# 16-head attentions: where VectorE multiplies the outputs, and which scores ScalarE reads straight from PSUM

**Profile.** The page is one execution under the profiler, slowest core; times in us unless marked ns, Lnnn a source line. Parts: engine busy times, 40 slices in busy tenths (PEclk is TensorE's granted clock), DMA queues, the critical chain, the costliest instruction groups (busy, mean ns, idle before and its releaser), DMA issues.

```text
span 995.6 us, 14324 instructions
## 1 busy us (share of the span) xinstructions
PE 898.6 (90%) x4548; PEld 575.2 (58%) x4568; DVE 667.9 (67%) x1167; ACT 560.8 (56%) x984; POOL 287.0 (29%) x283
## 2 busy tenths in 40 slices
PE   8999898999787787989779778999898999999997
PEld 4567545665344443445444444577544788888885
DVE  4666537776777559555737766453226999999996
ACT  5456525555553446454546542233366888888886
POOL 0111022331064200014506531543400333433440
PEclk9999999999997799996889989999999999999999
DMA  9000001111000000000000006320302999999992
GB/s 350 1 1 0 0 16 30 35 36 42 1 1 1 2 0 1 1 0 1 2 1 1 1 2 238 91 80 22 95 1 63 236 236 239 243 235 238 242 227 71
DMA packets 27743, 76.69 MB, mean 77 GB/s; under 512 B 4464, under 2 KB 10864, under 8 KB 27264
## 3 DMA queue, kind: packets, MB, share of 16 engines
q1 hardware_dynamic: 26448, 73.50, 26.7%
q0 software_dynamic: 1248, 2.57, 0.8%
HBM read 72.31 MB, written 5.27 MB: 78 GB/s over the span
## 4 chain that ended last, share of the span: by engine, by line
PE 62%; DVE 20%; ACT 10%; issue 4%; DMA 3%; POOL 1%; SPq 0%; DVEq 0%; another core or an unknown queue 0%; ACTq 0%; POOLq 0%
PE ps L797 8%; PE ps L799 7%; PE ps L798 7%; PE ps L1160 4%; PE ps L582 3%; DVE arena L736 3%; PE ps L590 3%; DVE arena L741 3%; DMA arena<-m_comb 2%; ACT arena L685 2%; PE ps L1176 2%; PE ps L281 2%; PE ps L601 2%; PE ps L1438 2%; PE ps L218 2%
## 5 line engine op out<-in xcount | busy, mean ns | idle before, releaser
L797 PE MATMUL ps<-parts 128*128 128x512 f32 x416 | 169.4, 407 | 8.5 <-DVE parts L1011 3.4
L799 PE MATMUL ps<-parts 128*128 128x512 f32 x416 | 162.4, 390 | 0.0
L798 PE MATMUL ps<-parts 128*128 128x512 f32 x416 | 162.2, 390 | 0.0
L827 ACT ACTIVATE parts<-ps 128x512 fp32r<-128x512 f32 x192 | 115.1, 600 | 61.8 <-PE ps L799 32.0
L831 DVE TENSOR_TENSOR parts<-ps,parts 128x512 fp32r<-128x512 f32 x192 | 132.4, 690 | 6.2 <-ACT parts L827 0.8
L2448 DVE TENSOR_TENSOR ps<-ps,arena 128x512 f32<-128x512 f32 x156 | 108.3, 694 | 7.5 <-DMA arena<-m_comb 6.4
L815 POOL TENSOR_TENSOR parts<-ring,zeros 128x1024 fp32r<-128x1024 f32 (+2 forms) x36 | 50.7, 1419 | 216.8 <-PE ps L799 179.7
L797 PEld LDWEIGHTS ps<-parts 128*128 128x128 f32 x416 | 78.2, 188 | 39.4 <-DVE parts L831 9.5
L685 ACT ACTIVATE arena<-arena 128x1024 f32<-128x1024 f32 x48 | 50.8, 1057 | 87.6 <-DVE arena L741 87.6
L1982 ACT ACTIVATE ps<-ps 128x512 f32<-128x512 f32 x156 | 90.8, 582 | 4.0 <-PE ps L799 1.2
L784 POOL TENSOR_TENSOR arena<-arena 128x512 f32<-128x512 f32 x42 | 53.2, 1267 | 129.3 <-ACT arena L685 129.3
(11 more groups left out here) (458 smaller groups left out, 1478.9 us busy)
## 6 DMA issues: line engine op xcount, KB each, us to landing
arena<-m_comb SPq DMA_DIRECT2D x156, 256.0 KB, 5.2
ring<-m_in SPq DMA_DIRECT2D x20, 512.0 KB, 7.7
arena<-m_in SPq DMA_DIRECT2D x4, 1408.0 KB, 10.6
pack<-pack_in SPq DMA_DIRECT2D x1, 2058.5 KB, 10.0
ring<-m_up_in SPq DMA_DIRECT2D x8, 256.0 KB, 2.7
slots_x<-empty_in SPq DMA_DIRECT2D x1, 1491.6 KB, 6.7
pack<-pack_in SPq DMA_DIRECT2D x1, 1186.0 KB, 14.6
pack<-pack_in SPq DMA_DIRECT2D x1, 1149.5 KB, 12.2
```

Source lines behind the costliest of these rows:

```text
L797: nc.tensor.matmul(dst, w_high, x_high, start=start, stop=False, skip_group_check=True)
L798: nc.tensor.matmul(dst, w_high, x_low, start=False, stop=False, skip_group_check=True)
L799: return nc.tensor.matmul(dst, w_low, x_high, start=False, stop=stop, skip_group_check=True)
L827: nc.scalar.activation(m_hh[0:rows, p], ps[0:rows, src, :], ACT.Copy).then_inc(R(t, "_hh"), 1)
```

**Starting point.**

- time, median of 3 runs: 996.26 us (993.65 to 997.07)
- the profiled execution's own time: 997.4 us
- its span: 995.6 us
- busy: TensorE, VectorE, ScalarE, GpSimd: 898.6, 667.9, 560.8, 287.0 us
- L736 maxima, 48: 58.5 us, 1218 ns each
- L741 subtraction, 48: 58.8 us, 1225 ns each
- L685 exponentials, 48: 50.8 us, 1057 ns each
- L694 copies of the turned heads, 48: 48.8 us, 1016 ns each

**Computes.**

```python
scores = jnp.einsum('bhqd,bhkd->bhqk', q, k) / jnp.sqrt(jnp.float32(HD))
scores = jnp.where(mask, jnp.float32(-1000000000000000.0), scores)   # masked ones only
attn = jax.nn.softmax(scores, axis=-1)
ctx = jnp.einsum('bhqk,bhkd->bhqd', attn, v)
ctx = ctx.transpose(0, 2, 1, 3).reshape(b, sq, d)
return ctx @ Wo + bo
```

**Change tried.**

`outputs(b - 2)` moves from ahead of the maxima of wave 1 to the end of the iteration, behind `inverse(b - 1)`. VectorE's subtraction writes only heads 2 to 7 of a wave. Heads 0 and 1 are exponentiated by ScalarE straight from PSUM, one call for each head with the negated maximum as the bias; a third call does the other six in SBUF. The semaphore `_p` therefore counts two for each wave. The scores of the next sequence wait for the two direct calls and the subtraction instead of the whole wave's exponentials. The maxima get a wait that keeps the old maxima until the direct calls have read them.

```diff
+DIRECT = 2
@@ LEFT (what each run leaves on the semaphores)
-"a_p": WAVES,
+"a_p": 2 * WAVES,
@@ turn (TensorE)
-                wait("_p", w + 1)
+                wait("_p", 2 * w + 2)
@@ narrow_tensor (TensorE)
                         wait("_z", w + 1)
-                        wait("_p", w + 1)
+                        wait("_p", 2 * w + 1)
                         scores(b + 1, v)
@@ exps (ScalarE)
                 wait("_z", w + 1)
-                nc.scalar.activation(a_p[:, v], a_p[:, v], ACT.Exp).then_inc(R(t, "_p"), 1)
+                for m in range(DIRECT):
+                    ins = nc.scalar.activation(a_p[:, v, m, :], ps[:, 2 * v, m * P:(m + 1) * P], ACT.Exp, bias=a_nmx[:, v, m:m + 1])
+                ins.then_inc(R(t, "_p"), 1)
+                nc.scalar.activation(a_p[:, v, DIRECT:], a_p[:, v, DIRECT:], ACT.Exp).then_inc(R(t, "_p"), 1)
@@ maxima (VectorE)
+                if w >= 2:
+                    wait("_p", 2 * w - 3)
                 nc.vector.tensor_reduce(a_nmx[:, v], sc, AX.X, ALU.max, negate=True).then_inc(R(t, "_mx"), 1)
...
-                nc.vector.tensor_tensor(a_p[:, v], sc, a_nmx[:, v].unsqueeze(2).to_broadcast([P, NH // 2, P]),
+                nc.vector.tensor_tensor(a_p[:, v, DIRECT:], sc[:, DIRECT:], a_nmx[:, v, DIRECT:].unsqueeze(2).to_broadcast([P, NH // 2 - DIRECT, P]),
                                         ALU.add).then_inc(R(t, "_z"), 1)
@@ inverse (VectorE)
                 wait("_added", 6 * b + 6)
-                wait("_p", 2 * b + 2)
@@ narrow_vector (VectorE)
             for b in range(B):
                 for v in range(2):
-                    if v == 1:
-                        if b >= 2:
-                            outputs(b - 2)
-                        if meanwhile:
-                            meanwhile(b)
+                    if v == 1 and meanwhile:
+                        meanwhile(b)
                     maxima(v, 2 * b + v)
                 if b > 0:
                     inverse(b - 1)
+                if b >= 2:
+                    outputs(b - 2)
             for b in range(B - 2, B):
                 outputs(b)
```

More of the change, by code:

```diff
@@ L506, in program @@
         LEFT = {"a_kproj": 2, "a_qproj": 2, "a_q_ready": 2, "a_k_ready": 2, "a_kb0": GH, "a_kb1": GH, "a_vproj": 1, "a_v_ready": 1,
-                "a_scores": WAVES, "a_mx": WAVES, "a_z": WAVES, "a_p": WAVES, "a_turned": WAVES,
+                "a_scores": WAVES, "a_mx": WAVES, "a_z": WAVES, "a_p": 2 * WAVES, "a_turned": WAVES,
                 "a_pt": WAVES, "a_added": 3 * (WAVES - 2), "a_weighed": B, "a_rec": B, "a_spread": B - 1, "a_oT": B, "a_rope_k": 0, "a_rope_q": 0,
```

**Effect.** New time over old: 0.9414, so faster.

The changed kernel takes 937.94 us (931.33 to 941.69) against 995.73 us for the kernel before, four runs of each: a ratio of 0.9414, 95% interval 0.9357 to 0.9471.

A forecast was written before the change was run, and what follows sets the result against it. A wait round three engines was taken to set the attention iterations' pace, with TensorE the next bound. Savings of 32 us, less a few for low-clock stretches and other VectorE work, gave about -29 us: 967 us, range 952 to 984.

The forecast's parts named there:

- The wait round three engines sets the pace: Attention iterations: VectorE idles 2.27 us of 8.22 until ScalarE's last copy; placing the output product later removes that wait.
- VectorE comes to 5.3 us an iteration, ScalarE to 4.7: Attention iterations: VectorE's work falls from 5.81 us with the shorter subtraction; ScalarE's rises from 4.11, about 0.3 a wave.
- TensorE is the next bound: Attention iterations after the change: TensorE limits them to about 6.7 us in the two masked attentions, 5.6 to 5.8 unmasked.
- 8.22 us stands for the iterations of all three attentions: Some six iterations count per attention: 1.5 us each in both masked ones, 2.4 in the unmasked, together 32 us.
- Stretches at the lower clock, and the other work of VectorE, gain nothing: Already TensorE-bound stretches at clock 0.50, and the first masked attention's other VectorE work, take a few us off the gain.
- The other side: TensorE drops to the lower clock in most iterations, each some 10 us or more, ending near 1005 us; slower given 0.04.

**Why the direction was right and the size wrong.**

The main cause of the outcome is the place of the output product in VectorE's program. Ahead of the maxima of wave 1 it made VectorE wait for ScalarE's last copy of the round. Of the 21 waits ahead of the product in the kernel before (57.7 us), 18 stood in this place, 46.5 us together, and three in the tails of the attentions. With nothing but the product moved to the end of the iteration the kernel took 948.95 us against 993.71, 4.9% or 44.8 us less; the three waits in the tails were left (12.2 us), and VectorE's idle time in the three attentions fell from 75.8 to 28.3 us. The direct exponentials with the product in its old place gave 1.8% (979.15 us), and both together 5.9% (937.94 us). The 11.0 us that the whole change takes beyond the move go with VectorE's shorter work: its busy time in the attentions is 136.1 us instead of 147.6, and its idle time stays (28.8 us).

- *The wait round three engines sets the pace, and the move takes it out.* Right. In the unchanged order an iteration stayed at 8.22 us even where zero matmuls held TensorE's clock at 1.00; with the move it fell to 5.93 to 6.76 us in the third attention, and with the whole change to 6.15.
- *VectorE comes to 5.3 us an iteration, ScalarE to 4.7.* Right for VectorE, 5.33 us; ScalarE came to 4.93. The subtraction of 768 columns takes 958 ns (0.93 us was estimated). Two direct calls together take 0.62 us and the call of 768 columns 0.84, in place of one call of 1.06. The Trainium skill, "ScalarE: Activation LUTs", section "What ACT_TABLE_LOAD costs", gives about 280 ns + 0.833 ns a column for a call whose bias is a pointer and 186 ns + 0.833 ns a column for one with immediates, less about 93 ns where calls follow each other. The trace agrees to about 5%: 367 ns for 128 columns with the maximum as bias (387 by the page), 842 ns for 768 columns (826).
- *TensorE is the next bound, at 6.7 us masked and 5.6 to 5.8 unmasked.* Right in the third attention, but not in size. I had taken the 6.46 us that TensorE was busy in an iteration before and added a little. After the change it is busy 6.15 of 6.15 us for the same work. The eight bursts of matmuls of an iteration last 6.97 us in sum in both kernels. Before, two of them begin after a gap; after, each of the eight begins 0.06 to 0.16 us before the end of the one ahead of it (ends of matmuls are modelled in these views). The Trainium skill, "Perfetto Trace Analysis", section "Identifying the Most-Contended Engine", warns that TensorE's matmul busy share is no good measure of how near it is to its limit, since pipelined matmuls look smaller in a trace. Here the difference went the other way: the busy time of the idle kernel was 5% above what the full one needs. In the other two attentions VectorE had become nearly as full as TensorE, or fuller. Two iterations of the first and one of the second after the change (us; busy us of TensorE, weight loads, VectorE, ScalarE, GpSimd; granted clock):

```profile
291.76:298.58 6.82, 6.82 (x71) 4.22 (x68) 6.65 (x10) 4.69 (x10) 6.16 (x7) 1.00 0.00 0
298.58:305.08 6.50, 6.50 (x65) 3.76 (x64) 6.33 (x11) 4.90 (x10) 5.31 (x6) 1.00 0.00 1
440.26:445.58 5.32, 4.76 (x52) 2.80 (x54) 5.18 (x9) 4.10 (x9) 4.32 (x6) 1.00 0.02 3
```

With the move alone the first of these iterations took 7.32 us, with 7.15 of VectorE work: it shrank with VectorE's work, by 0.50 us each. The unmasked iterations came to 5.3 to 6.2 us, 5.65 in the mean; that this lies in the range is in part luck, as the forecast gave TensorE alone as the reason.

- *8.22 us stands for the iterations of all three attentions, so each masked one gains 9 us and the unmasked one 14.4.* This step failed by most: these terms of the sum were too small. The pace of 8.22 us holds in the third attention; 13.6 us were gained there, in part since an iteration came to 6.15 us and not to 6.7. In the second 21.4 us were gained, in the first 22.3. There the same five iterations took 8.81 to 10.54 us before, and take 5.96 to 6.82 now. The trace before had it: the waits ahead of the product are up to 3.87 us long there, and VectorE's work on weights for a later part stood right behind them, in line with the maxima that everybody waited for. Before:

```profile
308.75 0.29 DVE L760 TENSOR_TENSOR arena<-ps,arena 128x128 f32<-128x128 f32 x1 [3.80 <-ACT arena L690]
308.96 0.75 DVE L2213 TENSOR_SCALAR arena<-arena 128x1152 f32<-128x1152 f32 x1
309.74 1.23 DVE L736 TENSOR_REDUCE arena<-ps 128x8 f32<-128x1024 f32 x1
```

and after, where such work fits into the time in which VectorE had waited:

```profile
306.32 0.96 DVE L747 TENSOR_TENSOR arena<-ps,arena 128x768 f32<-128x768 f32 x1
307.19 1.58 DVE L2219 TENSOR_TENSOR arena<-arena 128x1152 f32<-128x1152 f32 x1
308.69 1.21 DVE L742 TENSOR_REDUCE arena<-ps 128x8 f32<-128x1024 f32 x1
```

Two of the five also ran at about half the clock, with TensorE nearly full. Two neighbouring iterations, before, and then in the old order with zero matmuls in TensorE's gaps:

```profile
292.87:302.48 9.61, 6.47 (x61) 3.49 (x61) 7.17 (x10) 4.10 (x6) 6.08 (x6) 1.00 0.00 0
302.48:313.02 10.54, 10.09 (x57) 5.31 (x58) 6.57 (x11) 4.22 (x6) 4.90 (x6) 0.55 0.01 2
```

```profile
296.02:305.63 9.61, 9.50 (x89) 5.07 (x77) 7.17 (x10) 4.11 (x5) 6.07 (x6) 1.00 0.00 0
305.63:314.64 9.01, 7.68 (x66) 3.91 (x67) 6.57 (x9) 4.10 (x5) 5.48 (x6) 1.00 0.01 2
```

At the full clock, the old order took 8.22 us plus the work that VectorE had beyond 5.81 us: 9.58 and 8.98 by this sum, 9.61 and 9.01 measured. The lower clock made the second of them 1.53 us longer.

- *Stretches at the lower clock, and the other work of VectorE, gain nothing; a few us off.* Wrong for the other work of VectorE, as just shown. Of the clock it held only where the clock stayed low. One iteration of the second attention, before, with the move alone, and after the whole change:

```profile
444.70:452.57 7.87, 7.87 (x28) 4.20 (x32) 5.61 (x7) 4.38 (x5) 5.60 (x8) 0.50 0.00 0
```

```profile
428.38:436.26 7.88, 7.88 (x28) 4.21 (x32) 5.62 (x7) 4.38 (x5) 5.57 (x8) 0.50 0.00 0
```

```profile
422.94:428.79 5.85, 5.18 (x57) 3.05 (x56) 5.39 (x9) 5.71 (x11) 5.53 (x7) 1.00 0.00 0
```

The move alone gave nothing there. But elsewhere the clock did not stay low: with the move alone that of the first attention went from 0.83 to 1.00, and its iterations of 10.54 and 10.34 us (0.55 and 0.54) became 6.91 and 6.59. In the second attention one of 9.23 us (0.52) became 5.92 at 1.00; before the change TensorE had stood idle for 2.0 us around the start of it, just ahead of the lower clock. The Trainium skill, "TensorE: Matmul & The Clock Gate", section "What's actually happening", says that the gate passes half or all of the pulses, by how busy TensorE has been. The trace agrees: the windows here show 0.50 and 1.00, and means of the two.
- *The other side, a fall to the lower clock in most iterations, near 1005 us.* It did not come; the granted clock rose in all three attentions.

The clock rose with the gain, but did not bring it by itself. With the old order and zero matmuls in TensorE's gaps the clock of the three attentions was 0.95 to 0.96 and the kernel took 996.19 us, a ratio of 0.9993 (0.9957 to 1.0030). Four iterations that had run at 0.52 to 0.79 came down by 5.3 us together there, but the zero matmuls lengthened others (8.81 to 10.61 us in the first attention), so what the clock is worth without their cost stays open. It was needed, though: where it stayed at 0.50 the move gained nothing (7.88 us against 7.87). How the 57.3 us that the three attentions lost divide between shorter waits and shorter TensorE work can't be told apart, since the one brought the other. Whether the early scores add anything was not settled: without them the kernel took 941.74 us, and the intervals overlap.

**What to carry to other kernels.**

When a wait in an engine's program repeats in every iteration, add up its waits over all stages, without those that the change will leave (46.5 us here, and the move alone gained 44.8), before multiplying one typical iteration; stages that share a program text need not share a pace. Other work that stands behind such a wait lengthens the iteration by its own time, and fits into the idle time once the wait is gone. Put an operation that waits for another engine's last step behind the work that the others wait for, not ahead of it. A raised TensorE clock pays only where TensorE is what sets the pace.

**What the runs showed of the hardware.**

With four zero matmuls in the gap of each wave, one iteration of the second attention had TensorE busy 7.42 of 8.22 us at full clock, and still lasted the 8.22 us that it lasted with 5.41 us busy. And a busy time of 6.46 us, summed over an iteration with gaps, was work for 6.15 us without them, both at full clock.
